# Two-layer mean-aggregation graph kernel: each chunk of 125 edges counted into its own strip of 14 destinations, instead of two chunks into one strip of 24

## The chip, the cores and the metric

The kernel runs on one core of one Trainium2 chip. The time is the device time of one execution in microseconds (us), the median of the runs. PE is TensorE, DVE is VectorE, ACT is ScalarE, POOL is GpSimd, SP is SyncE, whose queue issues the DMAs.

## The reference

```python
deg = segment_sum(ones, dst, N);  deg_inv = 1 / max(deg, 1)
def layer(h, Ws, Wn, b):
    agg = segment_sum(h[src], dst, N)
    return h @ Ws + (agg * deg_inv[:, None]) @ Wn + b
h = relu(layer(x, Ws0, Wn0, b0))
out = layernorm(x + layer(h, Ws1, Wn1, b1))
```

x is 1250 x 1024 in float32, the four weights are 1024 x 1024, and there are 40000 edges. dst is sorted; it is drawn as 1250 times the square of a uniform number, so low destinations have many edges (1104 edges go to destination 0) and the last ones about 16 each. src is uniform.

## The kernel before

The gather and the sum over edges are replaced by a dense count matrix A: A[source, destination] is the number of edges between the two, and every sum over neighbours is a matrix product with A. A is held as unsigned 16-bit counts, 128 partitions (source modulo 128) by 10 blocks (source divided by 128) by 1280 destinations.

**How A is counted.** The edges are cut into NG = 160 groups of 250 (GE), each of CK = 2 chunks of 125 edges (one edge per partition). For each chunk DVE makes two one-hot tiles (`onehots`, lines 1163 to 1173): `lohot`, 125 x 128, which marks each edge's source modulo 128, and `qhot`, 125 x 240, which marks its source block and its destination's offset from the base of the group: 10 blocks times WIN = 24 destinations. PE multiplies them (`count`, lines 582 to 591): two matmuls, one per chunk, add up in one PSUM bank. ACT copies the 128 x 240 counts as 16-bit numbers into a stage (`take`, lines 854 to 860). POOL adds the stage to A at the group's base (`add`, lines 499 to 506), as 128 x 10 x 12 int32 words, two counts a word.

**What bounds the lead of one engine over the next.** The one-hots have HOT = 8 slots, PSUM has RING = 4 banks for the counts, and the stage has RING = 4 slots. So `count` of group s waits for the copy of group s-4, and `take` of s waits for the addition of s-4: PE can be at most 8 groups ahead of POOL. Each `add` waits for the addition before it, since strips can overlap. The bases stand in a small table; POOL loads eight of them into registers at a time (line 510).

**What the counting lies among.** PE does not count alone. `panel` (lines 641 to 673) computes x @ Wn0 for ten tiles t of 128 nodes with 48 matmuls of 512 columns each, and from t = 1 on counts 8 groups a tile, one before each 6 matmuls. ACT and DVE turn each finished tile into a high and a low half-precision part (lines 921 and 1245). `self_part` (lines 690 to 700) then computes x @ Ws0, 24 matmuls of 420 (or 410) columns for each feature block f and third n. Block 1 carries 8 groups, blocks 2 to 7 carry 72 groups, 12 per third, so one group for each 6 matmuls. Block 0's last third carries the last 8 groups, one for each 3 matmuls, and its other two thirds (48 matmuls) carry none. After them PE waits for `A_ready`: DVE has waited until POOL has added all 160 groups and has turned A from 16-bit integers into half-precision numbers (line 1342). Everything behind, degrees (line 750), neighbour products (line 736) and the second layer, needs A.

**Other work of the helpers in this stage.** ACT and DVE split Ws0 into high and low parts: `split` (line 886) on ACT after some of its `take`s, `low_part` (line 316) on DVE, and for the first three of eight pieces `low_ws0` (lines 521 and 524) on POOL, once after groups 31, 39 and 47. Each piece's high part waits for the low part before it. All engines run their queues in the order of the code.

**The table of bases** (lines 1099 to 1145) is made at the start by DVE: the smallest and largest destination of each group; the base is the smallest rounded down to an even number. From them come flags that choose between one pass over the edges (every group fits its strip, fewer than SAME = 7 groups go to one destination alone, and the order is right) and a general path of NWIN passes over all edges, one per strip of WIN destinations.

Of the kernel before, what the change touches and what calls it, by code (L numbers as in the profile page):

```python
# [6 lines left out]
ALU = mybir.AluOpType  # L7
ACT = mybir.ActivationFunctionType
AX = mybir.AxisListType
F32 = mybir.dt.float32  # L10
# [6 lines left out]
P = 128  # L17
WIN = 24
# [6 lines left out]
def gnn_kernel(nc, x, src, dst, Wn0, Ws0, b0, Wn1, Ws1, b1, out):  # L25
# [9 lines left out]
    GE = CK * EP  # L35
    NG = E // GE
# [3 lines left out]
    assert TP == P and NWIN * WIN <= NPAD and D == P * KT and E == GE * NG and HD <= 512 and HN <= 512  # L40
# [7 lines left out]
    NR = NG // GR  # L48
    GT = 8
# [42 lines left out]
    with ExitStack() as ctx:  # L92
        def sb(name, shape, dt):
            return ctx.enter_context(nc.sbuf_tensor(name, shape, dt))

        def sem(name):
            return ctx.enter_context(nc.semaphore(name))
# [9 lines left out]
        basebc = sb("basebc", [P, NG], F32)  # L107
        base_i = sb("base_i", [1, NG], I32)
# [12 lines left out]
        SG = sb("SG", [P, 2, GR], F32)  # L121
# [16 lines left out]
        stage = scratch[:, QH:QH + RING * HN].bitcast(U16).rearrange("p (s j w) -> p s j w", s=RING, j=JT)  # L138
        stage32 = scratch[:, QH:QH + RING * HN].bitcast(I32).rearrange("p (s j w) -> p s j w", s=RING, j=JT)
# [88 lines left out]
        counts_copied = sem("counts_copied")  # L228
        counts_added = sem("counts_added")
# [148 lines left out]
        def apart(eng):  # L378

            eng.sem_inc(passed, 1)  # L380
# [96 lines left out]
        def _(pool):  # L477
# [21 lines left out]
            def add(s, r, first, base):  # L499

                if not first:
                    pool.wait_ge(counts_added, s)
                pool.wait_ge(counts_copied, s + 1)
                apart(pool)
                a = A32[0:TP, :, bass.ds(base, WIN // 2)]
                pool.tensor_tensor(a, a, stage32[0:TP, r], ALU.add).then_inc(counts_added, 1)  # L506

            def adds(i):

                _, bases = nc.values_load_multi_w_load_instructions(  # L510
                    base_i[0:1, bass.ds(LOT * i, LOT)], engines=[pool.engine], min_val=0,
                    max_val=(NPAD - WIN) // 2, skip_runtime_bounds_check_because="clamped where it is computed")
                for r in range(LOT):
                    add(LOT * i + r, r % RING, isinstance(i, int) and i == 0 and r == 0, bases[r])
# [30 lines left out]
            with pool.If(nwin > 1):  # L545
                with pool.Fori(1, nwin) as w:
                    with pool.Fori(0, NG // RING) as i:
                        for r in range(RING):
                            add(w * NG + RING * i + r, r, False, w * (WIN // 2))
# [18 lines left out]
        def _(pe):  # L568

            pe.wait_ge(consts_ready, 2)  # L570
            for t in range(2):
                pe.wait_ge(edges_float, t + 1)
                for b in range(GR * CK):
# [5 lines left out]
            pe.matmul(ps[:, 5, 0:2 * NG], ones[0:NR, :], eb.rearrange("p a g h -> p (a g h)"), start=True,  # L579
                      stop=True).then_inc(edges_spread, 1)  # L580
# [510 lines left out]
        def _(dve):  # L1091
# [12 lines left out]
            rows = ef[:, 0, :].rearrange("p (h e) -> p h e", h=GR)  # L1104
            least, top = SG[0:NR, 0], SG[0:NR, 1]
# [3 lines left out]
            for m in range(2):  # L1109
                for h in range(GR):  # L1110
                    ins = dve.tensor_scalar(eb[:, m, :, h], ident[0:NR, 0:NR], SG[0:NR, m, h:h + 1], None, ALU.mult)
            ins.then_inc(edges_diag, 1)
# [3 lines left out]
            srcp = ps[0:EP, 7, 0:GR * CK * NR].rearrange("p (k g) -> p k g", k=GR * CK)  # L1116
            dstp = ps[0:EP, 6, 0:GR * CK * NR].rearrange("p (k g) -> p k g", k=GR * CK)
            dve.tensor_copy(dv, dstp)
            link(dve.tensor_scalar(lov, srcp, 1.0 / TP, 0.5 / TP - 0.5, ALU.mult, ALU.add))
            R = 1.5 * 2.0 ** 23  # L1120
# [4 lines left out]
            link(dve.tensor_copy(lt[:, 0:2].rearrange("p a g -> p (a g)"), ps[:, 5, 0:2 * NG]))  # L1125
            least, top = lt[:, 0], lt[:, 1]

            base = basebc[:]
            link(dve.tensor_scalar(base, least, 0.5, -0.25, ALU.mult, ALU.add))
            dve.tensor_tensor(gflag, top, least, ALU.is_equal)  # L1130
            link(dve.tensor_scalar(base, base, R, -R, ALU.add, ALU.add))
            dve.tensor_reduce(fl[:, 1:2], gflag, AX.X, ALU.add)
            link(dve.tensor_scalar(base, base, 2.0, float(NPAD - WIN), ALU.mult, ALU.min))
            link(dve.tensor_tensor(gflag, top, base, ALU.subtract))
            link(dve.tensor_reduce(fl[:, 0:1], gflag, AX.X, ALU.max))
            link(dve.tensor_tensor(gflag[:, 1:NG], top[:, 0:NG - 1], least[:, 1:NG], ALU.is_gt))
            link(dve.tensor_reduce(fl[:, 2:3], gflag[:, 1:NG], AX.X, ALU.max))

            dve.tensor_scalar(fl[:, 3:4], fl[:, 0:1], float(WIN), None, ALU.is_lt)
            link(dve.tensor_scalar(fl[:, 4:5], fl[:, 1:2], float(SAME), None, ALU.is_lt))  # L1140
            link(dve.tensor_tensor(fl[:, 5:6], fl[:, 3:4], fl[:, 4:5], ALU.mult))
            link(dve.tensor_tensor(fl[:, 6:7], fl[:, 5:6], fl[:, 2:3], ALU.is_gt))
            dve.tensor_scalar(nwin_i[0:1, 0:1], fl[0:1, 6:7], -float(NWIN - 1), float(NWIN), ALU.mult, ALU.add)
            link(dve.tensor_scalar(base, base, fl[:, 6:7], None, ALU.mult))
            dve.tensor_scalar(base_i[:], basebc[0:1], 0.5, None, ALU.mult).then_inc(table_ready, 1)

            def find_q(step):

                bb = basebc[0:EP].rearrange("p (g h c) -> p h c g", h=GR, c=1).to_broadcast([EP, GR, CK, NR])
                qv = q[0:EP]  # L1150
                step(dve.tensor_tensor(qv.rearrange("p (h c) g -> p h c g", h=GR),
                                       dv.rearrange("p (h c) g -> p h c g", h=GR), bb, ALU.subtract))
# [463 lines left out]
```

## Time and profile before

| | us |
|---|---|
| median of the runs | 660.97 |
| all runs | 660.38, 660.97, 836.02 |
| span of the profiled execution, first to last instruction | 658.7 |
| PE busy in that span | 621.9 |
| DVE busy | 481.7 |
| ACT busy | 291.8 |
| POOL busy | 120.0 |

The span is 2.3 us shorter than the median. A matmul's duration in the trace is its time through the array, so matmuls overlap, and the cost of one in a row of them is the spacing of starts. The start of an instruction, minus the end of the one before it on its engine, is the engine's idle time; what ended it stands in square brackets in the timeline.

### The profile page before, as it was taken

Reading aid. Unit: us, or ns where it says so; the run is one execution under the profiler, and the core shown is the slowest. Engines: PE = TensorE matmul, PEld = TensorE weight load, DVE = VectorE, ACT = ScalarE, POOL = GpSimd, SP = SyncE. Lnnn points to the kernel's source line nnn. Section 1 sums busy time; section 2 is a strip of 40 time slices with the busy share of each in tenths; the row PEclk is TensorE's granted clock in tenths of the full one; section 3 lists DMA queues with packets and bytes.
Section 4 is the critical chain, followed back from the end, with each engine's and each line's share of the span. In section 5 each row is a group of like instructions: output and inputs, shape, how many; then the busy total and the mean of one; then the engine's idle time right before and its main releaser. Section 6 shows DMA issues by size and latency. Waiting matters only on the chain.

```text
span 658.7 us, 10999 instructions
## 1 busy us (share of the span) xinstructions
PE 621.9 (94%) x3288; PEld 324.3 (49%) x3288; DVE 481.7 (73%) x1195; ACT 291.8 (44%) x528; POOL 120.0 (18%) x199
## 2 busy tenths in 40 slices
PE   4789999998999999999999799999999999999994
PEld 3645545544666666655555444444444444444442
DVE  7898688868877777459799986664366689676743
ACT  6674634344344444315767545443232212255542
POOL 4002327532233333300000000000042232000000
PEclk9799999999999999999999999999999999999998
DMA  8705000000000000044544000000345431611111
GB/s 326 261 32 224 1 2 0 0 1 1 0 1 1 0 0 0 2 161 138 186 155 128 34 0 1 0 2 1 107 181 192 165 148 53 237 65 64 66 65 56
DMA packets 14991, 50.35 MB, mean 76 GB/s; under 512 B 2488, under 2 KB 2648, under 8 KB 14944
## 3 DMA queue, kind: packets, MB, share of 16 engines
q1 hardware_dynamic: 14944, 49.77, 21.1%
q8 instruction: 24, 0.39, 0.3%
q14 instruction: 23, 0.19, 0.1%
HBM read 40.45 MB, written 9.31 MB: 76 GB/s over the span
## 4 chain that ended last, share of the span: by engine, by line
PE 73%; DVE 17%; DMA 3%; ACT 3%; issue 2%; SPq 1%; DVEq 0%; ACTq 0%
PE ps L794 24%; PE ps L697 15%; PE ps L831 13%; PE ps L669 13%; PE ps L588 5%; DMA ws<-in_L_gnn_W_neigh 2%; DVE xz L1409 2%; DVE scratch L1360 2%; DVE hmx L1353 1%; DVE wn L316 1%; DVE scratch L1367 1%; DVE wn L1417 1%; DVE table L1433 1%; PE ps L750 1%; SPq L390 1%
## 5 line engine op out<-in xcount | busy, mean ns | idle before, releaser
L794 PE MATMUL ps<-xz,wn 128*128 128x512 f16 x600 | 133.6, 382 | 5.9 <-DVE wn L1417 4.0
L669 PE MATMUL ps<-wn,xz 128*128 128x512 f16 x480 | 115.0, 378 | 2.8 <-DVE wn L316 1.4
L697 PE MATMUL ps<-xz,ws 128*128 128x420 f16 (+1 forms) x576 | 116.1, 339 | 0.0
L859 ACT ACTIVATE scratch<-ps 128x240 uint16<-128x240 f32 x160 | 58.6, 370 | 113.7 <-PE ps L588 112.1
L1169 DVE TENSOR_SCALAR lohot<-iota_lo,table 125x128 f16<-125x128 f16 x320 | 89.8, 281 | 25.1 <-PE ps L588 24.7
L506 POOL TENSOR_TENSOR A<-A,scratch 128x120 int32 x160 | 73.5, 459 | 181.8 <-ACT scratch L859 176.2
L1171 DVE TENSOR_SCALAR scratch<-iota_q,table 125x240 f16<-125x240 f16 x320 | 105.1, 328 | 0.3 <-issue 0.3
L794 PEld LDWEIGHTS ps<-xz,wn 128*128 128x128 f16 x600 | 58.9, 98 | 78.1 <-issue 8.2
L736 PE MATMUL ps<-A,zh 128*128 128x420 f16 (+1 forms) x480 | 84.7, 340 | 0.0
L831 PE MATMUL ps<-wn,A 128*128 128x512 f16 x200 | 75.8, 379 | 0.0
L831 PE MATMUL ps<-ws,A 128*128 128x512 f16 x200 | 75.8, 379 | 0.0
L697 PEld LDWEIGHTS ps<-xz,ws 128*128 (+1 forms) x576 | 55.7, 97 | 33.2 <-ACT scratch L859 0.3
L669 PEld LDWEIGHTS ps<-wn,xz 128*128 128x128 f16 (+1 forms) x480 | 46.4, 97 | 44.9 <-DVE xz L1197 1.8
L736 PEld LDWEIGHTS ps<-A,zh 128*128 (+1 forms) x480 | 46.9, 98 | 37.6
L588 PE MATMUL ps<-scratch,lohot 125*128 125x240 f16 x320 | 58.5, 265 | 4.0 <-DVE scratch L1171 3.1
L562 POOL TENSOR_TENSOR scratch<-scratch,zh 128x1024 f32<-128x1024 f32 x10 | 26.0, 2608 | 155.0 <-DMA scratch<-in_x 155.0
L794 PE MATMUL ps<-ws,wn 128*128 128x512 f16 x240 | 53.4, 379 | 0.3 <-ACT scratch L1051 0.3
L588 PEld LDWEIGHTS ps<-scratch,lohot 125*128 125x128 f16 x320 | 31.1, 98 | 35.1 <-DVE scratch L1171 4.2
L794 PEld LDWEIGHTS ps<-ws,wn 128*128 128x128 f16 x240 | 23.4, 98 | 28.9 <-issue 0.8
L968 ACT ACTIVATE zh<-scratch,b0h 128x420 f32<-128x420 f32 (+1 forms) x24 | 15.3, 639 | 44.8 <-DVE scratch L1367 22.4
L1522 DVE SCALAR_TENSOR_TENSOR scratch<-ps,dinvT,scratch 128x512 f32<-128x512 f32 x20 | 14.2, 745 | 24.2 <-POOL scratch L562 22.0
L831 PEld LDWEIGHTS ps<-wn,A 128*128 128x128 f16 x200 | 19.6, 98 | 23.6
(193 smaller groups left out, 664.0 us busy)
## 6 DMA issues: line engine op xcount, KB each, us to landing
ws<-in_L_gnn_W_neigh SPq DMA_DIRECT2D x16, 512.0 KB, 4.4
zh<-in_x SPq DMA_DIRECT2D x9, 512.0 KB, 7.6
scratch<-in_x SPq DMA_DIRECT2D x9, 512.0 KB, 3.3
ws<-in_L_gnn_W_neigh SPq DMA_DIRECT2D x4, 1024.0 KB, 16.7
ws<-in_L_gnn_W_self SPq DMA_DIRECT2D x4, 1024.0 KB, 8.8
ws<-in_L_gnn_W_self SPq DMA_DIRECT2D x8, 512.0 KB, 3.6
wn<-in_L_gnn_W_self SPq DMA_DIRECT2D x8, 512.0 KB, 4.7
partial<-scratch SPq DMA_DIRECT2D x8, 512.0 KB, 3.1
```

Source lines behind the costliest of these rows:

```text
L506: pool.tensor_tensor(a, a, stage32[0:TP, r], ALU.add).then_inc(counts_added, 1)
L562: pool.tensor_tensor(xres[n % 2], xres[n % 2], b1bc, ALU.add).then_inc(xb_ready, 1)
L588: ins = pe.matmul(ps[0:TP, 8 - banks + r, 0:HN], lohot[0:EP, slot, k, :], qhot[0:EP, slot, k, :], start=(k == 0), stop=(k == CK - 1))
L669: ins = pe.matmul(ps[0:TP, 2 * r + half, :], lhs(a, k, t), w[:, k, b, half * HD:(half + 1) * HD], start=(k == 0 and a == 0 and b == 0), st ...
L697: ins = pe.matmul(ps[:, b, 0:CH[n]], ws[:, k, a, bass.ds(f * P, P)], xT[h][:, k, CO[n]:CO[n] + CH[n]], start=(k == 0 and a == 0 and h == 0 ...
L736: ins = pe.matmul(ps[:, n, 0:CH[n]], z[a], AF[0:TP, j, CO[n]:CO[n] + CH[n]], start=(j == 0 and a == 0 and not with_rest), stop=(j == JT - ...
L794: ins = pe.matmul(ps[:, b, :], slot[:, k, a, :], Tm[m][:, k, w, :], start=(m in (1, 2, 5) and k == 0 and a == 0 and w == 0), stop=(k == HK ...
L831: ins = pe.matmul(ps[0:TP, g + half, :], AF[0:TP, j, t * TP:(t + 1) * TP], z1[b][:, j, half * HD:(half + 1) * HD], start=(j == 0 and b == ...
L859: act.activation(stage[0:TP, r], ps[0:TP, 8 - banks + r % banks, 0:HN].rearrange("p (j w) -> p j w", j=JT), ACT.Copy).then_inc(counts_copi ...
L968: act.activation(H[f][:, CO[n]:CO[n] + CH[n]], pre[:, n, 0:CH[n]], ACT.Relu, bias=b0h[:, f:f + 1]).then_inc(h32_ready, 1)
L1169: dve.tensor_scalar(lohot[0:EP, r, k, :], iota_lo[0:EP, :], lo[0:EP, b, bass.ds(row, 1)], None, ALU.is_equal)
L1171: ins = dve.tensor_scalar(qhot[0:EP, r, k, :], iota_q[0:EP, :], q[0:EP, b, bass.ds(row, 1)], None, ALU.is_equal)
```

## The change

WIN becomes 14, and each chunk keeps a strip and a base of its own. The two matmuls of a group no longer add up: they write two neighbouring pieces of 140 columns of one PSUM bank. ACT copies both at once (280 columns). POOL adds them one after the other, at two bases, each 128 x 10 x 7 words; the second waits for the first through a new semaphore, `first_added`. POOL loads eight bases for each four groups. The one-hot `qhot` is 140 wide. The table holds 320 bases; some of the flags are now computed before the values are spread over the partitions. The one-pass path asks that each chunk fits 14 destinations.

```diff
-WIN = 24
+WIN = 14
@@ count @@
-                    ins = pe.matmul(ps[0:TP, 8 - banks + r, 0:HN], lohot[0:EP, slot, k, :],
-                                    qhot[0:EP, slot, k, :],
-                                    start=(k == 0), stop=(k == CK - 1))
+                    ins = pe.matmul(ps[0:TP, 8 - banks + r, k * HN:(k + 1) * HN], lohot[0:EP, slot, k, :],
+                                    qhot[0:EP, slot, k, :], start=True, stop=True)
@@ take @@
-                act.activation(stage[0:TP, r], ps[0:TP, 8 - banks + r % banks, 0:HN].rearrange("p (j w) -> p j w", j=JT),
+                act.activation(stage[0:TP, r], 
+                               ps[0:TP, 8 - banks + r % banks, 0:CK * HN].rearrange("p (c j w) -> p c j w", c=CK, j=JT),
                                ACT.Copy).then_inc(counts_copied, 1)
@@ add and adds @@
-            def add(s, r, first, base):
+            def add(s, r, first, bases):
 
                 if not first:
                     pool.wait_ge(counts_added, s)
                 pool.wait_ge(counts_copied, s + 1)
-                apart(pool)
-                a = A32[0:TP, :, bass.ds(base, WIN // 2)]
-                pool.tensor_tensor(a, a, stage32[0:TP, r], ALU.add).then_inc(counts_added, 1)
+                for k in range(CK):
+                    if k:
+                        pool.wait_ge(first_added, s + 1)
+                    apart(pool)
+                    a = A32[0:TP, :, bass.ds(bases[k], WIN // 2)]
+                    pool.tensor_tensor(a, a, stage32[0:TP, r, k], ALU.add).then_inc(
+                        counts_added if k == CK - 1 else first_added, 1)
 
             def adds(i):
 
-                _, bases = nc.values_load_multi_w_load_instructions(
-                    base_i[0:1, bass.ds(LOT * i, LOT)], engines=[pool.engine], min_val=0,
-                    max_val=(NPAD - WIN) // 2, skip_runtime_bounds_check_because="clamped where it is computed")
                 for r in range(LOT):
-                    add(LOT * i + r, r % RING, isinstance(i, int) and i == 0 and r == 0, bases[r])
+                    if r % RING == 0:
+                        _, bases = nc.values_load_multi_w_load_instructions(
+                            base_i[0:1, bass.ds(CK * (LOT * i + r), CK * RING)], engines=[pool.engine], min_val=0,
+                            max_val=(NPAD - WIN) // 2,
+                            skip_runtime_bounds_check_because="clamped where it is computed")
+                    add(LOT * i + r, r % RING, isinstance(i, int) and i == 0 and r == 0,
+                        bases[CK * (r % RING):CK * (r % RING + 1)])
@@ the table: DVE @@
+            dve.tensor_tensor(flags[:, 0:GR], top.rearrange("p (h c) -> p h c", c=CK)[:, :, CK - 1],
+                              least.rearrange("p (h c) -> p h c", c=CK)[:, :, 0], ALU.is_equal)
+            link(dve.tensor_scalar(low_even, least, 0.5, -0.25, ALU.mult, ALU.add))
+            dve.tensor_tensor(flags[:, GR + GC:GR + 2 * GC - 1], top[:, 0:GC - 1], least[:, 1:GC], ALU.is_gt)
...
+            link(dve.tensor_scalar(low_even, low_even, 2.0, float(NPAD - WIN), ALU.mult, ALU.min))
+            dve.scalar_tensor_tensor(flags[:, GR:GR + GC], top, -float(WIN), low_even, ALU.add, ALU.is_ge)
...
-            link(dve.tensor_copy(lt[:, 0:2].rearrange("p a g -> p (a g)"), ps[:, 5, 0:2 * NG]))
...
+            link(dve.tensor_copy(ltab, ps[:, 5, 0:SPREAD]))
...
+            link(dve.scalar_tensor_tensor(fl[:, 6:7], fl[:, 0:1], float(SAME), fl[:, 4:5], ALU.is_lt, ALU.mult))
```

On POOL, in the loop that adds groups 48 to 159 (order of the instructions, with what each waits for; ISA and REGISTER_ALU are short instructions of its sequencer), before:

```order
L542 ISA
L510 TENSOR_LOAD base_i
L503 REGISTER_ALU [waits counts_added]
L506 ISA [waits counts_copied]
L506 TENSOR_TENSOR A<-A,scratch 128x10x12
L503 REGISTER_ALU [waits counts_added]
L506 ISA [waits counts_copied]
L506 TENSOR_TENSOR A<-A,scratch 128x10x12
```

and now:

```order
L553 ISA
L520 TENSOR_LOAD base_i
L507 REGISTER_ALU [waits counts_added]
L513 ISA [waits counts_copied]
L513 TENSOR_TENSOR A<-A,scratch 128x10x7
L513 ISA [waits first_added]
L513 TENSOR_TENSOR A<-A,scratch 128x10x7
L507 REGISTER_ALU [waits counts_added]
L513 ISA [waits counts_copied]
L513 TENSOR_TENSOR A<-A,scratch 128x10x7
L513 ISA [waits first_added]
L513 TENSOR_TENSOR A<-A,scratch 128x10x7
```

Each group now has two additions in a chain, the second behind a wait for the first, where it had one.

On PE, in the products of the loop over feature blocks 2 to 7 (ps is PSUM, xz and ws hold x and Ws0), before:

```order
L697 MATMUL ps<-xz,ws 128x420 x6
L584 REGISTER_ALU
L588 MATMUL ps<-scratch,lohot 128x240 [waits counts_copied,onehots_made]
L588 MATMUL ps<-scratch,lohot 128x240
L697 MATMUL ps<-xz,ws 128x420 x6
```

and now:

```order
L706 MATMUL ps<-xz,ws 128x420 x6
L594 REGISTER_ALU
L598 MATMUL ps<-scratch,lohot 128x140 [waits counts_copied,onehots_made]
L598 MATMUL ps<-scratch,lohot 128x140
L706 MATMUL ps<-xz,ws 128x420 x6
```

Nothing moves on PE: the two counting matmuls have 140 columns in place of 240, in the same place and behind the same waits.

## Rows read from the trace of the kernel before

**Rows 1.** The page: its span, and PE's busy time

```profile
span 658.7 us, 10999 instructions
...
PE 621.9 (94%) x3288; PEld 324.3 (49%) x3288; DVE 481.7 (73%) x1195; ACT 291.8 (44%) x528; POOL 120.0 (18%) x199
```

**Rows 2.** Windows: stretch, its length, busy time (instructions) of each engine

```profile
88.00:147.00 59.00, 59.00 (x316) 30.42 (x314) 48.50 (x170) 23.55 (x49) 29.88 (x46) 1.00 0.00 1
147.00:167.50 20.50, 16.87 (x90) 8.34 (x89) 17.45 (x62) 8.85 (x15) 5.99 (x11) 1.00 0.00 1
...
179.50:270.00 90.50, 90.50 (x575) 55.74 (x574) 67.96 (x286) 37.34 (x90) 31.95 (x72) 1.00 0.00 1
270.00:283.50 13.50, 13.50 (x83) 7.78 (x82) 3.49 (x1) 2.72 (x8) 3.50 (x8) 1.00 0.01 2
```

**Rows 3.** The page's costliest groups: the counting's instructions on each engine

```profile
L859 ACT ACTIVATE scratch<-ps 128x240 uint16<-128x240 f32 x160 | 58.6, 370 | 113.7 <-PE ps L588 112.1
...
L506 POOL TENSOR_TENSOR A<-A,scratch 128x120 int32 x160 | 73.5, 459 | 181.8 <-ACT scratch L859 176.2
L1171 DVE TENSOR_SCALAR scratch<-iota_q,table 125x240 f16<-125x240 f16 x320 | 105.1, 328 | 0.3 <-issue 0.3
...
L588 PE MATMUL ps<-scratch,lohot 125*128 125x240 f16 x320 | 58.5, 265 | 4.0 <-DVE scratch L1171 3.1
```

**Rows 4.** Timeline, PE: one counting pair (start, duration, idle in brackets)

```profile
201.25 0.37 PE L588 MATMUL ps<-scratch,lohot 125*128 125x240 f16 x2
...
201.45 1.23 PE L697 MATMUL ps<-xz,ws 128*128 128x420 f16 x6
```

**Rows 5.** Timeline, PE: sixteen matmuls of 128 columns in a row

```profile
26.93 1.08 PE L600 MATMUL ps<-ws 128*128 128x128 bf16 x16
```

**Rows 6.** Timeline, POOL: one piece of Ws0 and the additions that piled up behind it

```profile
99.08 1.89 POOL L521 TENSOR_TENSOR ws<-ws,S 128x1024 f32 x1
101.27 2.13 POOL L524 TENSOR_TENSOR ws<-ws  x1 [0.29 <-POOL ws L521]
103.35 0.41 POOL L506 TENSOR_TENSOR A<-A,scratch 128x120 int32 x1
104.09 0.44 POOL L506 TENSOR_TENSOR A<-A,scratch 128x120 int32 x1 [0.33 <-POOL A L506]
```

**Rows 7.** Timeline, POOL: the first two additions

```profile
56.26 0.51 POOL L506 TENSOR_TENSOR A<-A,scratch 128x120 int32 x1 [48.02 <-ACT scratch L859]
57.05 0.48 POOL L506 TENSOR_TENSOR A<-A,scratch 128x120 int32 x1 [0.28 <-POOL A L506]
```

**Rows 8.** Single lines of the code: durations in ns, min/median/max

```profile
L506 POOL TENSOR_TENSOR A<-A,scratch x160: 403/442/948, 56.3 to 275.8; 128x120 int32 x160
...
L562 POOL TENSOR_TENSOR scratch<-scratch,zh x10: 2342/2690/2846, 481.0 to 547.3; 128x1024 f32<-128x1024 f32 x10
...
L510 POOLq TENSOR_LOAD <-base_i x20: 562/567/597, 18.3 to 269.6; - x20
```

**Rows 9.** Timeline, DVE, beside the addition at 103.35

```profile
103.37 0.47 DVE L1171 TENSOR_SCALAR scratch<-iota_q,table 125x240 f16<-125x240 f16 x1
103.76 0.24 DVE L1169 TENSOR_SCALAR lohot<-iota_lo,table 125x128 f16<-125x128 f16 x1
103.92 0.27 DVE L1171 TENSOR_SCALAR scratch<-iota_q,table 125x240 f16<-125x240 f16 x1
```

**Rows 10.** Timeline, all engines: from the last addition to the first use of A

```profile
275.82 0.44 POOL L506 TENSOR_TENSOR A<-A,scratch 128x120 int32 x1 [0.33 <-POOL A L506]
276.97 3.49 DVE L1342 CAST A<-A 128x12800 f16<-128x12800 uint16 x1 [7.50 <-POOL A L506]
...
283.45 5.57 PE L750 MATMUL ps<-A,ones 128*128 128x420 f16 x30
```

**Rows 11.** Start of the program: timeline of PE

```profile
17.64 1.06 PE L616 MATMUL ps<-ident,zh 128*128 128x128 f32 x8 [1.69 <-DVE base_i L1145]
```

**Rows 12.** The chain of work that ended last, its first long piece

```profile
7.91 15.71 DMA ws<-in_L_gnn_W_neigh
```

More of the change, by code:

```diff
@@ L39, in gnn_kernel @@
     HN = JT * WIN
-    assert TP == P and NWIN * WIN <= NPAD and D == P * KT and E == GE * NG and HD <= 512 and HN <= 512
+    NB = NG * CK
+    assert TP == P and NWIN * WIN <= NPAD and D == P * KT and E == GE * NG and HD <= 512 and CK * HN <= 512
     CH = [420, 420, N - 840]
@@ L578, in _ @@
             pe.wait_ge(edges_diag, 1)
-            pe.matmul(ps[:, 5, 0:2 * NG], ones[0:NR, :], eb.rearrange("p a g h -> p (a g h)"), start=True,
-                      stop=True).then_inc(edges_spread, 1)
+            pe.matmul(ps[:, 5, 0:SPREAD], ones[0:NR, :], eb, start=True, stop=True).then_inc(edges_spread, 1)
             def count(s, r, slot, banks):
@@ L1103, in _ @@
             dve.wait_ge(edges_float, 2)
-            rows = ef[:, 0, :].rearrange("p (h e) -> p h e", h=GR)
-            least, top = SG[0:NR, 0], SG[0:NR, 1]
+            rows = ef[:, 0, :].rearrange("p (h e) -> p h e", h=GC)
+            least, top, low_even = SG[0:NR, 0], SG[0:NR, 1], SG[0:NR, 2]
+            flags = eb[:, (GC + 2) * NR:SPREAD]
+            R = 1.5 * 2.0 ** 23
             link(dve.tensor_reduce(least, rows, AX.X, ALU.min))
             link(dve.tensor_reduce(top, rows, AX.X, ALU.max))
-            dve.wait_ge(consts_ready, 2)
@@ new lines, in _ @@
+            dve.tensor_tensor(flags[:, GR + GC:GR + 2 * GC - 1], top[:, 0:GC - 1], least[:, 1:GC], ALU.is_gt)
+            link(dve.tensor_scalar(low_even, low_even, R, -R, ALU.add, ALU.add))
+            link(dve.tensor_scalar(low_even, low_even, 2.0, float(NPAD - WIN), ALU.mult, ALU.min))
+            dve.scalar_tensor_tensor(flags[:, GR:GR + GC], top, -float(WIN), low_even, ALU.add, ALU.is_ge)
+            dve.wait_ge(consts_ready, 2)
+            for h in range(GC):
+                dve.tensor_scalar(eb[:, 0:GC * NR].rearrange("p (g h) -> p g h", h=GC)[:, :, h], ident[0:NR, 0:NR],
+                                  low_even[:, h:h + 1], None, ALU.mult)
@@ L1134, in _ @@
[L1134 to L1141, printed above, removed]
@@ L1142, in _ @@
-            link(dve.tensor_tensor(fl[:, 6:7], fl[:, 5:6], fl[:, 2:3], ALU.is_gt))
+            link(dve.tensor_copy(ltab, ps[:, 5, 0:SPREAD]))
+            first_of_row, last_of_row = ltab[:, GC * NR:(GC + 1) * NR], ltab[:, (GC + 1) * NR:(GC + 2) * NR]
+            total = ltab[:, (GC + 2) * NR:SPREAD]
+            dve.tensor_reduce(fl[:, 0:1], total[:, 0:GR], AX.X, ALU.add)
+            link(dve.tensor_tensor(gflag[:, 1:NR], last_of_row[:, 0:NR - 1], first_of_row[:, 1:NR], ALU.is_gt))
+            dve.tensor_reduce(fl[:, 1:2], total[:, GR:GR + 2 * GC - 1], AX.X, ALU.add)
@@ L1143, in _ @@
+            link(dve.tensor_reduce(fl[:, 2:3], gflag[:, 1:NR], AX.X, ALU.max))
+            link(dve.tensor_tensor(fl[:, 3:4], fl[:, 1:2], fl[:, 2:3], ALU.add))
+            link(dve.tensor_scalar(fl[:, 4:5], fl[:, 3:4], 0.5, None, ALU.is_lt))
+            link(dve.scalar_tensor_tensor(fl[:, 6:7], fl[:, 0:1], float(SAME), fl[:, 4:5], ALU.is_lt, ALU.mult))
             dve.tensor_scalar(nwin_i[0:1, 0:1], fl[0:1, 6:7], -float(NWIN - 1), float(NWIN), ALU.mult, ALU.add)
-            link(dve.tensor_scalar(base, base, fl[:, 6:7], None, ALU.mult))
+            link(dve.tensor_scalar(basebc[:], ltab[:, 0:NB], fl[:, 6:7], None, ALU.mult))
```

45 lines of the change are left out of this document (19 added, 26 removed).

## The prediction

> **What bounds the kernel now.** I read the page's totals first, then busy time by stage, then the counting's instructions one engine after the other. PE is busy for 621.9 of the 658.7 us of the span [rows 1]. In the stages that count it is never idle between 88 and 147 us nor between 179.5 and 270 us; only around 147 to 167.5 us does it lose 3.6 us, where ACT and DVE hand the pieces of Ws0 to each other [rows 2]. So today a counting matmul costs its full PE time, and the helpers' time costs nothing as long as they keep up. The reader should see who has room: in 179.5 to 270 us, 72 groups at 1.257 us each, POOL is busy for 31.95 us, which looks like two thirds idle. That is the figure to distrust. POOL's additions are linked, each waiting for the one before, and a link costs idle time too. That shows only where additions piled up: behind a piece of Ws0, one starts 0.74 us after the other, 0.41 of it busy, 0.33 the link [rows 6].
>
> **PE: what is removed.** Two counting matmuls of 240 columns take 0.20 us of the row (201.25 to 201.45) [rows 4], 0.102 each, which is their 240 columns at 2.4 GHz, the level that a granted clock of 1.00 [rows 2] means. With 140 columns the same rate gives 0.060. The nearest row for short matmuls, each with its own weights, is sixteen of 128 columns in 1.08 us, 0.067 each [rows 5]. I take 0.063 for 140 columns: a group saves 0.077 us, and 160 groups 12.3 us. That is the most the change can bring: nothing else on PE changes. (At 0.060 to 0.073 each, 9 to 13 us.) The Trainium skill ("TensorE: Matmul & The Clock Gate", Back-to-back issue gap) gives about 81 ns for a sustained weight load and matmul of 128 columns. By it a group would save some 0.04 us and the whole 6 us; the trace's 0.067 speaks against it, and I don't use it.
>
> **ACT and DVE.** ACT copies 280 columns in place of 240: 370 ns [rows 3] become an estimated 410, with room (23.55 of 59 us busy) [rows 2]: nothing. DVE's wide one-hot starts its successor 0.19 us later (an estimate from its 0.03 us longer duration), the narrow one of 128 columns 0.16 us, both in free steps [rows 9]; with 140 columns it is near the narrow one, so a group saves 0.05 us. Against that, DVE stands still while POOL adds: the one-hot started at 103.37 let the next start only at 103.76, when the addition of 103.35 ended [rows 6, 9]. Now two one-hots of a group are held, for about 0.34 us each, and two are free: 0.68 + 0.33 = 1.01 us a group against PE's 1.18. It still fits. The Trainium skill ("SBUF — State Buffer") calls this pair of ports an exclusive lock held for the whole instruction; the trace agrees (0.39 us held against 0.16 to 0.19 free). By a shared bandwidth instead, DVE would have more room, and the sum would be the same.
>
> **POOL: what is added.** One addition of 120 words becomes two of 70. From 120 words (least 403 ns) to 1024 (least 2342 ns) a word costs 2.145 ns [rows 8], so the median of 442 ns becomes 442 - 50 x 2.145 = 335 ns. The second addition is linked to the first. One link costs 0.33 us in the loops, with a register instruction in it, and 0.28 us without [rows 6, 7]; a group now has one of each. Term by term, for a group when POOL is behind:
> - two additions, 2 x 0.335 = 0.67 us;
> - two links, 0.33 + 0.28 = 0.61 us;
> - a load of bases (567 ns on the sequencer [rows 8]) after every four groups instead of eight. It runs beside the last addition and its link (0.335 + 0.33 us), and an estimated 0.12 us sticks out: 0.03 us a group;
> - an addition that comes after 0.28 us meets a one-hot under way and waits for it: 0.48 and 0.51 us in place of 0.442 [rows 7], 0.04 us a group.
>
> That is 1.35 us a group, against 0.74 before and against the 1.18 us (1.257 - 0.077) at which PE now wants to run. POOL becomes the bound in the long stage; with a lead of 8 groups PE is held only later, and then all the time.
>
> **The sum**, as POOL's own chain. It starts at 56.26 us [rows 7] and would hardly pause:
> - 160 groups x 1.35 = 216.0 us;
> - three pieces of Ws0, each 103.35 - 99.08 = 4.27 us [rows 6]: 12.8 us;
> - less the last link: its end comes at 56.3 + 216.0 + 12.8 - 0.3 = 284.8 us, where it was 276.3 (275.82 + 0.44);
> - DVE's cast starts 0.71 us after it and takes 3.49 [rows 10], and PE follows 0.1 later: A is used at 289.1 us, where it was 283.45.
>
> Before, the cast was over at 280.5, 3 us before PE came for A: the 48 matmuls that count nothing covered it. Now PE waits. Everything behind the first use of A is unchanged and shifts by 289.1 - 283.45 = +5.6 us. PE's 12.3 us are spent on waits, and more: at the ring from 88 us on (about 12 us), and for A at the end (8 groups behind are 10.8 us, and 4.3 for the cast, against 9.35 us from PE's last counting to its need of A: about 6 us). From 658.7 the span becomes 664.3; the runs lie 2.3 us above the span, so 660.97 + 5.6 = 666.6. I take 667.
>
> Ends of the terms: additions at the minimum, 403 - 107 = 296 ns, and no collision, no late load: 0.59 + 0.61 = 1.20 us a group. On the other side the words of a cheaper slope (1.89 us for 1024 [rows 6], some 1.65 ns a word from the 403 on) give 442 - 83 = 0.36 us, with both additions colliding by 0.05 and the load late by 0.2 us in four groups: 0.82 + 0.61 + 0.05 = 1.48 us. Runs of 7 words instead of 12 may cost something that no row shows. Break-even is where POOL's chain ends as PE wants A before: (283.45 - 4.3 + 0.3 - 56.3 - 12.8) / 160 = 1.315 us a group. Each 0.01 us is 1.6 us of time.
>
> **The table at the start.** DVE makes six small operations and two 80 x 80 ones more before the bases are spread, and about nine of 160 columns fewer behind it. PE waits 1.69 us for the table [rows 11], but the chain runs through the first loads of weights until 7.91 + 15.71 = 23.6 us [rows 12], 6 us after. I cost it at nothing. If the table came 2 us later that cover would still hold; without it, it would be those 2 us.
>
> **Rivals.**
> - *A: POOL keeps up, and PE's gain comes through.* At about 1.22 us a group POOL's chain ends at 268 us, PE is the bound in 88 to 270 us, and PE's 12.3 us are saved there. The last 8 groups come 0.65 us apart (three matmuls, half of 1.257 - 0.20, and a pair of 0.126) and POOL needs 0.57 us more for each: it ends 4.6 us later behind PE than before, which uses up the 3 us of cover and 1.6 us more. 12.3 - 1.6, less some 2 us in 147 to 167.5 us where PE isn't the bound: about 8 to 9 us faster, 652. For it: the fastest additions are 403 ns and POOL looks idle for two thirds. Against it: the links, and 442 as the median.
> - *B: slower, by POOL's link and collisions.* If a group costs 1.45 us, each 0.01 over the forecast's 1.35 is 1.6 us: +16, 683. It is one mechanism: an addition and a one-hot each wait for the other's end, and with twice as many additions they meet twice as often. It decides (over 2% slower) from 1.40 us a group on. For it: of POOL's rows the mean is 459 and not 442 [rows 3], and ACT, held by POOL, also holds up the pieces of Ws0. Against it: one-hots of 0.16 us leave little to collide with.
> - *C: a chunk doesn't fit 14 destinations,* and the general path runs 90 passes over all edges, at over a millisecond. From the drawn edges, the largest offset of a destination from its chunk's base is 9, and 6 groups go to one destination alone, under the 7 allowed. So hardly.
>
> **How the numbers follow.** Forecast (POOL at 1.27 to 1.39 us a group, 655 to 673 us) 0.50; A 0.26; B 0.22; others, C among them, 0.02. A measurement of this kernel can tell 2% from no change, that is 647.8 and 674.2 us. Faster by more needs all of PE's gain at its upper bound and no wait for A: 0.03. Slower by more is B and a little of the forecast's upper edge: 0.23. The rest, 0.74, is the same. The range leaves out the outer half of B and the best of A: 653 to 680.
>
> **What would show it.** Counting pairs spaced 0.12 to 0.13 us on PE. POOL's additions 0.30 to 0.36 us, in pairs 0.6 us apart, a group every 1.35 us without a break from about 190 us on. In the stage of 179.5 to 270 us PE idle before counting matmuls, released by ACT's copy, itself held by POOL. PE idle before line 759 (the degrees), released by the cast. Wrong would be the first use of A before 283 us, or PE busy without a gap up to it.

## The result, and the profile after

The changed kernel takes 672.86 us (median of 4 runs, 671.79 to 673.57) against 661.1 us for the kernel before on the same chip: ratio 1.0164, 95% interval 1.0134 to 1.0194 (the quotient of the two medians is 1.018). It is slower by 11.8 us, within the 2% that counted as the same. One of the four runs of the kernel before took 836.02 us and is left out of the ratio; without it the median is 660.97 us.

The page of the changed kernel, its totals and the counting's groups, answers to [rows 1, 3]:

```profile
span 671.9 us, 11517 instructions
...
PE 618.5 (92%) x3288; PEld 312.9 (47%) x3288; DVE 470.9 (70%) x1197; ACT 294.7 (44%) x528; POOL 157.0 (23%) x359
...
L513 POOL TENSOR_TENSOR A<-A,scratch 128x70 int32 x320 | 111.4, 348 | 157.0 <-POOL A L513 78.6
...
L868 ACT ACTIVATE scratch<-ps 128x280 uint16<-128x280 f32 x160 | 63.8, 403 | 126.9 <-POOL A L513 67.7
...
L1183 DVE TENSOR_SCALAR scratch<-iota_q,table 125x140 f16<-125x140 f16 x320 | 88.5, 277 | 0.2 <-issue 0.2
...
L598 PE MATMUL ps<-scratch,lohot 125*128 125x140 f16 x320 | 45.8, 226 | 15.6 <-DVE scratch L1183 6.8
```

PE, DVE and POOL spend less on each instruction, ACT a little more on its wider copy, and POOL is still busy for only 23%. What turned round is who waits for whom. ACT's copy waited for PE before (112.1 us, [rows 3]); now it waits most for POOL, and POOL for its own last addition. The waits of the changed kernel (us in total, times, longest):

```profile
POOL A L513 <- POOL A L513: 78.6, 271, 0.9
...
ACT scratch L868 <- POOL A L513: 67.7, 72, 4.8
```

The windows answer to [rows 2]; the last three divide the tail where its pace changes:

```profile
88.00:147.00 59.00, 55.16 (x309) 27.03 (x307) 45.95 (x164) 22.73 (x47) 36.65 (x77) 1.00 0.00 1
147.00:167.50 20.50, 14.96 (x73) 6.75 (x73) 15.04 (x52) 9.47 (x15) 11.55 (x26) 0.92 0.00 1
182.00:280.00 98.00, 92.15 (x604) 50.88 (x601) 60.46 (x284) 39.58 (x93) 48.59 (x145) 1.00 0.00 1
280.00:286.00 6.00, 1.47 (x6) 0.62 (x6) 0.00 (x0) 1.61 (x4) 3.00 (x10) 0.78 0.01 3
286.00:292.00 6.00, 6.00 (x24) 2.81 (x23) 2.09 (x1) 0.00 (x0) 1.80 (x6) 0.65 0.01 3
292.00:298.00 6.00, 6.00 (x36) 3.29 (x35) 1.57 (x2) 0.00 (x0) 0.00 (x0) 1.00 0.17 36
```

PE was never idle in 88 to 147 us and in 179.5 to 270 us; now it loses 3.8 us in the one and 5.9 us in 182 to 280, stands still for most of 280 to 286, and then runs at a mean granted clock of 0.65. The tail, in the timeline of all engines, answers to [rows 10]:

```profile
284.59 11.44 PE L706 MATMUL ps<-xz,ws 128*128 128x420 f16 x48 [4.53 <-ACT scratch L868]
...
288.88 0.32 POOL L513 TENSOR_TENSOR A<-A,scratch 128x70 int32 x1 [0.25 <-POOL A L513]
289.91 3.50 DVE L1354 CAST A<-A 128x12800 f16<-128x12800 uint16 x1 [20.07 <-POOL A L513]
295.86 1.41 PE L759 MATMUL ps<-A,ones 128*128 128x420 f16 x7
```

POOL's last addition ends 12.9 us later than before, A is ready at 293.4, and the degrees start at 295.86 where they started at 283.45: +12.4 us. Behind them little changes (671.9 - 295.9 = 376.0 us; before 375.2). So nearly the whole loss arises ahead of the degrees. (It is 12.4 us there and 11.8 in the medians; the profiled execution of the changed kernel, 673.57 us, is its slowest.)

### The profile page after: what moved, and what is told of

Its sections match the earlier page's. It is cut to its first block, busy times and chain, and to the rows that moved or that the text cites. A ratio compares the mean times of both kernels' runs of the same rounds, so it can differ in the third digit from the quotient of the medians.

```text
span 671.9 us, 11517 instructions
## 1 busy us (share of the span) xinstructions
PE 618.5 (92%) x3288; PEld 312.9 (47%) x3288; DVE 470.9 (70%) x1197; ACT 294.7 (44%) x528; POOL 157.0 (23%) x359
## 4 chain that ended last, share of the span: by engine, by line
PE 57%; DVE 16%; issue 8%; POOL 8%; ACT 4%; POOLq 3%; DMA 1%; ACTq 0%; DVEq 0%
PE ps L803 24%; PE ps L840 13%; PE ps L678 9%; POOL A L513 7%; PE ps L706 7%; DVE xz L1421 2%; PE ps L598 2%; DVE scratch L1372 2%; DVE wn L320 1%; DVE hmx L1365 1%; DVE xz L1209 1%; DVE scratch L1379 1%; POOLq L520 1%; ACT ws L896 1%; DVE table L1445 1%
## 5 line engine op out<-in xcount | busy, mean ns | idle before, releaser
L513 POOL TENSOR_TENSOR A<-A,scratch 128x70 int32 x320 | 111.4, 348 | 157.0 <-POOL A L513 78.6
L868 ACT ACTIVATE scratch<-ps 128x280 uint16<-128x280 f32 x160 | 63.8, 403 | 126.9 <-POOL A L513 67.7
L1183 DVE TENSOR_SCALAR scratch<-iota_q,table 125x140 f16<-125x140 f16 x320 | 88.5, 277 | 0.2 <-issue 0.2
L706 PEld LDWEIGHTS ps<-xz,ws 128*128 (+1 forms) x576 | 53.5, 99 | 38.6 <-ACT scratch L868 4.9
L678 PEld LDWEIGHTS ps<-wn,xz 128*128 128x128 f16 (+1 forms) x480 | 44.6, 98 | 44.9 <-issue 3.0
L598 PE MATMUL ps<-scratch,lohot 125*128 125x140 f16 x320 | 45.8, 226 | 15.6 <-DVE scratch L1183 6.8
L598 PEld LDWEIGHTS ps<-scratch,lohot 125*128 125x128 f16 x320 | 28.5, 98 | 53.2 <-DVE scratch L1183 15.0
L840 PEld LDWEIGHTS ps<-ws,A 128*128 128x128 f16 x200 | 19.6, 98 | 23.6
```

The lines of the kernel that those rows point to most:

```text
L513: pool.tensor_tensor(a, a, stage32[0:TP, r, k], ALU.add).then_inc(counts_added if k == CK - 1 else first_added, 1)
L598: ins = pe.matmul(ps[0:TP, 8 - banks + r, k * HN:(k + 1) * HN], lohot[0:EP, slot, k, :], qhot[0:EP, slot, k, :], start=True, stop=True)
L678: ins = pe.matmul(ps[0:TP, 2 * r + half, :], lhs(a, k, t), w[:, k, b, half * HD:(half + 1) * HD], start=(k == 0 and a == 0 and b == 0), st ...
L706: ins = pe.matmul(ps[:, b, 0:CH[n]], ws[:, k, a, bass.ds(f * P, P)], xT[h][:, k, CO[n]:CO[n] + CH[n]], start=(k == 0 and a == 0 and h == 0 ...
L840: ins = pe.matmul(ps[0:TP, g + half, :], AF[0:TP, j, t * TP:(t + 1) * TP], z1[b][:, j, half * HD:(half + 1) * HD], start=(j == 0 and b == ...
L1183: ins = dve.tensor_scalar(qhot[0:EP, r, k, :], iota_q[0:EP, :], q[0:EP, b, bass.ds(row, 1)], None, ALU.is_equal)
```

## What a group costs on POOL

The timeline of POOL in the long stage (start, duration, idle in brackets):

```profile
245.99 0.33 POOL L513 TENSOR_TENSOR A<-A,scratch 128x70 int32 x1 [0.25 <-POOL A L513]
247.19 0.32 POOL L513 TENSOR_TENSOR A<-A,scratch 128x70 int32 x1 [0.87 <-ACT scratch L868]
247.76 0.33 POOL L513 TENSOR_TENSOR A<-A,scratch 128x70 int32 x1 [0.25 <-POOL A L513]
248.42 0.32 POOL L513 TENSOR_TENSOR A<-A,scratch 128x70 int32 x1 [0.33 <-POOL A L513]
...
251.44 0.32 POOL L513 TENSOR_TENSOR A<-A,scratch 128x70 int32 x1 [0.25 <-POOL A L513]
252.40 0.32 POOL L513 TENSOR_TENSOR A<-A,scratch 128x70 int32 x1 [0.64 <-ACT scratch L868]
```

Within a group the link costs 0.25 us, from one group to the next 0.33. In front of every fourth group stands the load of eight bases: the gap is 0.64 us in the middle of the loop and 0.87 at its turn. ACT is named there as the releaser, but its copy had long been done; what came last is POOL's own queue. The load, read for line 520 in two short windows (its duration in ns, then its start in us):

```profile
L520 POOLq TENSOR_LOAD <-base_i x1: 562/562/562, 251.5 to 251.5; - x1
...
L520 POOLq TENSOR_LOAD <-base_i x1: 567/567/567, 246.3 to 246.3; - x1
```

In mid-loop it starts with the addition before it (251.5), ends at 252.07, and the next addition starts 0.33 us behind it: the load hides under the addition, but not under the link, which comes again behind it. At the turn it starts only at 246.3, when the addition of 245.99 ends, so nothing hides it, and the same 0.33 follows. The first additions of groups 80 and 152 are 97.30 us apart (182.19 and 279.49), 1.351 us a group.

## The experiments

The comparisons are with the kernel before on the same chip, as ratio with its 95% interval. "Us a group" is the spacing of POOL's first additions from group 80 to group 152 (1.263 before, 1.351 after); where POOL keeps up, it is PE's pace. "Deg" is the start of the degrees in the profiled execution (283.45 before, 295.86 after).

| kernel | median us (range) | ratio | us a group | deg |
|---|---|---|---|---|
| one addition a group | 649.33 (647.12 to 649.54) | 0.981 (0.978 to 0.984) | 1.184 | 271.4 |
| two additions, no link | 650.57 (650.12 to 651.64) | 0.984 (0.982 to 0.987) | 1.185 | 272.4 |
| before, addition in two halves | 670.5 (670.2 to 671.05) | 1.014 (1.012 to 1.016) | 1.313 | 292.6 |
| before, strip of 18 | 653.88 (653.61 to 655.03) | 0.990 (0.987 to 0.992) | 1.217 | 276.4 |
| strips of 10 | 662.24 (660.11 to 663.2) | 1.001 (1.000 to 1.002) | 1.284 | 285.0 |
| 16 bases a load | 675.34 (673.65 to 676.45) | 1.022 (1.020 to 1.024) | 1.386 | 296.5 |
| block 0 released early | 672.61 (671.67 to 673.39) | 1.017 (1.015 to 1.018) | 1.36 | 293.7 |
| strips of 10, 16 bases, early | 661.95 (659.57 to 664.11) | 1.000 (0.999 to 1.002) | 1.30 | 283.3 |
| early, and PE's pause filled | 669.36 (669.0 to 669.96) | 1.012 (1.011 to 1.013) | 1.358 | 293.5 |
| strips of 10, early, filled | 658.77 (658.06 to 659.74) | 0.996 (0.995 to 0.997) | 1.284 | 283.6 |

### Is it POOL? One addition a group

```diff
-                for k in range(CK):
-                    if k:
-                        pool.wait_ge(first_added, s + 1)
-                    apart(pool)
...
+                apart(pool)
+                a = A32[0:TP, :, bass.ds(bases[0], WIN // 2)]
+                pool.tensor_tensor(a, a, stage32[0:TP, r, 0], ALU.add).then_inc(counts_added, 1)
```

> The changed kernel, with the second chunk's strip never added to A (half of the edges are left out of the counts; everything else is done). Theory, POOL's chain of linked additions is the bound: with one addition of 70 words a group POOL needs about 0.33 + 0.33 = 0.66 us, keeps up, and PE's narrower matmuls show in full: 648 to 653 us. Rival, the narrow matmuls bring nothing because of their weight loads: it stays at 660 or above. Rival, DVE's one-hots or ACT's wider copy are the bound: it stays near 670.

Measured: 649.33 us, with half of the edges left out of A. One window of 180 to 265 us shows PE without a gap:

```profile
180.00:265.00 85.00, 85.00 (x578) 51.00 (x577) 49.77 (x265) 39.35 (x91) 27.46 (x75) 1.00 0.00 1
```

All of PE's gain is there (661.26 - 649.33 = 11.9 us; the prediction's term is 12.3), and nothing else of the change costs anything that can be seen: not the wider copy, not the table.

### Link or port? As many additions, without the link

The second addition writes its sum to a place of its own in place of A, and waits for nothing of POOL. The next group's first addition waits only for the first one before it, so both links of a group are gone.

```diff
-                    if k:
-                        pool.wait_ge(first_added, s + 1)
...
+                    else:
+                        pool.tensor_tensor(dump[0:TP, r], stage32[0:TP, r, k], stage32[0:TP, r, k], ALU.add).then_inc(
+                            counts_added, 1)
```

> The changed kernel with as many additions of the same size on POOL, but the second of each group goes to a place of its own that nothing reads (the second chunk is left out of A), so it needs no wait for the first, and the next group's first waits only for the first. Theory, the links are what costs: a group takes POOL about two busy times, 0.65 to 0.80 us, it keeps up, and the time falls to that of the kernel with one addition, 648 to 654 us. Rival, the additions' busy time and their hold on DVE's port cost: 320 additions hold DVE as before, and the time stays at 667 to 673 us.

Measured: 650.57 us, 1.2 us over one addition a group. The timeline of POOL:

```profile
242.31 0.39 POOL L515 TENSOR_TENSOR A<-A,scratch 128x70 int32 x1 [0.36 <-ACT scratch L872]
242.66 0.29 POOL L517 TENSOR_TENSOR scratch<-scratch 128x70 int32<-128x70 int32 x1
243.48 0.39 POOL L515 TENSOR_TENSOR A<-A,scratch 128x70 int32 x1 [0.52 <-ACT scratch L872]
```

The second starts 0.35 us behind the first's start in place of 0.57, and POOL again waits for ACT. DVE meets twice the additions of the kernel with one, and it costs 1.2 us in all. What the change pays for is the chain, not the ports that DVE and POOL share. (A second addition in place in A may run a little longer, 0.32 for 0.29 us.)

### The split alone: the old strip, added in two halves

```diff
+                for k in range(2):
+                    if k:
+                        pool.wait_ge(first_added, s + 1)
...
+                    a = A32[0:TP, 5 * k:5 * k + 5, bass.ds(base, WIN // 2)]
```

> The kernel before, with each group's addition done in two linked halves, 5 source blocks of 12 words each (60 words). PE, ACT and DVE have the work of the kernel before, the result is the same. Theory, POOL's chain: two additions of 0.31, links of 0.25 and 0.33, collisions and loads 0.06 to 0.09, so 1.27 to 1.30 us a group, over PE's 1.257: slower than the kernel before, 666 to 672 us, with PE waiting around 136 to 165 us and at the end. Rival, what costs is PE's side or the wider copy: no change, 660 to 662 us.

Measured: 670.5 us, +9.2. PE does exactly the work of before, POOL adds exactly as many words, and most of the change's loss is there, with the same tail: a pause of PE of 4.39 us, and behind it the 48 matmuls in 10.8 us. Its timeline:

```profile
240.50 0.31 POOL L510 TENSOR_TENSOR A<-A,scratch 128x60 int32 x1 [0.26 <-POOL A L510]
241.14 0.33 POOL L510 TENSOR_TENSOR A<-A,scratch 128x60 int32 x1 [0.33 <-ACT scratch L864]
```

A linked piece of 60 words takes 0.31 to 0.33 us where 120 took 0.44: halving the words saves a quarter, and each piece brings a gap. (The second line names ACT, but its gap is the link's 0.33 us.)

### Fewer words: strips of 10, and a narrower single strip

The first sets WIN = 10 in the changed kernel, the second WIN = 18 in the kernel before.

```diff
-WIN = 14
+WIN = 10
```

> The changed kernel with strips of 10 destinations (the largest offset in these chunks is 9): additions of 50 words, matmuls of 100 columns, copies of 200. Theory: each addition is 20 words x 2.1 ns = 0.043 us shorter, 0.086 a group, so POOL takes 1.26 us instead of 1.35; over 80 groups 7 us, and some more around 130 to 165 us: 661 to 666 us. Rival, additions have a floor near 0.33 us: 671 to 673. PE gains little of its own, as its weights take some 0.06 us.

> The kernel before with a strip of 18 destinations for the group of two chunks (the largest offset in these edges is 17). One addition of 90 words a group, matmuls of 180 columns. Theory: PE saves 2 x (0.102 - 0.078) = 0.048 us a group, 7.7 us in all, and no helper gets more to do: 652 to 655 us, faster than both kernels. Rival, a matmul with its own weight load has a floor near 0.08 or above: 655 to 658 us.

Measured: 662.24 us and 653.88 us. Additions of 50 words take 307 ns in the mean, those of 90 words 400 ns:

```profile
L513 POOL TENSOR_TENSOR A<-A,scratch 128x50 int32 x320 | 98.4, 307 | 159.5 <-ACT scratch L868 83.7
```

```profile
L506 POOL TENSOR_TENSOR A<-A,scratch 128x90 int32 x160 | 64.0, 400 | 184.2 <-ACT scratch L859 177.8
```

With strips of 10 an addition is 0.041 us shorter, and POOL's period falls by 0.067 us, to 1.284: two additions save 0.08, and the loads, beside shorter additions, stick out a little more. That is below the prediction's break-even of 1.315, and the time is back at that of before. With one strip of 18 there is one link a group, PE is busy in every microsecond from 182 to 265, and the kernel beats both by 7.4 us and 19 us. It keeps the old code; that every group of these edges fits 18 destinations is a property of these edges.

### The load: 16 bases at once

```diff
-                    if r % RING == 0:
...
+                _, bases = nc.values_load_multi_w_load_instructions(
+                    base_i[0:1, bass.ds(CK * LOT * i, CK * LOT)], engines=[pool.engine], min_val=0,
```

> The changed kernel, with the bases loaded sixteen at a time, once in eight groups as before the change. In the trace of the changed kernel the link that holds a load is 0.63 to 0.64 us in place of 0.33 where POOL is behind. Theory: 20 loads less, some 15 of them where POOL is behind, 0.31 us each: POOL's chain ends 4 to 6 us earlier, 667 to 669.5 us. Rival, the load is hidden by additions already: 672 to 673 us.

Measured: 675.34 us, slower and not faster. The load (line 518, the profile's single-line view) and the addition behind it:

```profile
L518 POOLq TENSOR_LOAD <-base_i x9: 1050/1052/1054, 179.7 to 268.7; - x9
```

```profile
246.04 0.33 POOL L513 TENSOR_TENSOR A<-A,scratch 128x70 int32 x1 [0.25 <-POOL A L513]
247.78 0.37 POOL L513 TENSOR_TENSOR A<-A,scratch 128x70 int32 x1 [1.41 <-ACT scratch L867]
```

Eight registers take 0.566 us and sixteen 1.052: 61 ns each and some 80 ns once. My expectation took the load for a fixed cost. Here every load stands at the loop's turn, where it starts only as the addition before it ends (246.3, the addition ended at 246.37), so nothing hides it; of the two short loads the one in mid-loop hides beside an addition. In eight groups 1.41 - 0.33 = 1.08 us stick out, in the changed kernel 0.31 + 0.54 = 0.85.

### The tail: block 0 released early

PE's wait for all 160 copies, ahead of the 48 matmuls that count nothing, becomes a wait for the copies that free the two banks they write.

```diff
-            pe.wait_ge(counts_copied, nwin * NG)
             for n in range(2):
+                pe.wait_ge(counts_copied, NG - 3 + n)
                 self_part(0, n, SELF[n], 0, 0, 0)
```

> The changed kernel, with PE's last two thirds of block 0, which count nothing, waiting only for the copy that empties the bank each is to write (group 156, then 157) and not for the last copy (group 159). Theory: PE starts them 3 groups of 1.22 us earlier, its pause is shorter, and the stretch of 6 us in which its granted clock was at 0.65 shrinks or goes; A is then what ends the wait, at about the same time as now (293.4), 2.4 us before its first use in the changed kernel: 670 to 671.5 us. Rival, the clock and the wait for the last copies don't matter: 672 to 673.5.

Measured: 672.61 us, no gain. The timeline of PE, and windows from 288 us on:

```profile
293.69 8.32 PE L760 MATMUL ps<-A,ones 128*128 128x420 f16 x30 [3.99 <-DVE A L1355]
```

```profile
290.00:292.00 2.00, 0.00 (x0) 0.00 (x0) 1.99 (x1) 0.00 (x0) 0.00 (x0) 1.00 0.52 145
292.00:294.00 2.00, 0.31 (x1) 0.13 (x2) 1.51 (x1) 0.00 (x0) 0.00 (x0) 0.61 1.06 360
294.00:296.00 2.00, 2.00 (x7) 0.91 (x6) 0.00 (x0) 0.00 (x0) 0.00 (x0) 0.50 0.99 332
296.00:298.00 2.00, 2.00 (x7) 0.90 (x6) 0.59 (x1) 0.00 (x0) 0.00 (x0) 0.50 0.99 389
```

The degrees start 2.2 us earlier, as expected. But the pause, 4.0 us, now stands ahead of them, and behind it the granted clock is 0.50, the level of 1.2 GHz: the 30 matmuls take 8.32 us in place of 5.57 [rows 10]. The half clock moved with the pause and took back the gain. That a pause can have this price could be read before: in the kernel before, PE waits 3.98 us for DVE in the second layer, and behind that wait twelve matmuls take 4.44 us where fourteen soon take 3.19:

```profile
377.53 4.44 PE L794 MATMUL ps<-xz,wn 128*128 128x512 f16 x12 [3.98 <-DVE wn L1417]
...
382.03 3.19 PE L794 MATMUL ps<-xz,wn 128*128 128x512 f16 x14
```

```profile
378.00:382.00 4.00, 4.00 (x13) 1.69 (x12) 3.96 (x9) 1.89 (x3) 0.00 (x0) 0.57 0.00 0
```

The next kernel has the same tail, with strips of 10 and 16 bases a load:

> The three together: strips of 10, sixteen bases a load, the early start of the parts that count nothing. Theory: POOL 1.22 us a group against PE's 1.18: 655 to 660 us, better than the kernel before but no better than one strip of 18 a group (653.9), as POOL still has two links a group. Rival: the gains overlap, 661 or more.

It missed too (661.95 us), for the two reasons just shown: gaps of 1.45 us at the loads, and a pause of 3.24 us with the half clock behind it (the degrees' 30 matmuls take 7.07 us).

### Is it the pause? Filled with matmuls that nobody reads

```diff
+                if n == 0:
+                    pe.wait_ge(counts_copied, NG)
+                    for g in range(24):
+                        pe.matmul(ps[:, 7, 0:CH[0]], ws[:, g % KT, 0, 0:P], xT[0][:, g % KT, 0:CH[0]],
+                                  start=True, stop=True)
```

> The kernel of e5_early_part (block 0's two last thirds wait for the copies of groups 157 and 158 only), and between those two thirds 24 more matmuls of 420 columns, whose results nobody reads, in the bank of the last group's counts (they wait for all 160 copies). They fill the 4 us for which PE stood idle for A; POOL's chain is not touched. Theory 1, the half clock comes from PE's pause: without the pause the granted clock stays at 1.00 through the degrees, whose 30 matmuls take 5.57 us again in place of 8.32; the degrees start at 293.7 us as in e5, the span is about 669.0 us and the median about 669.8 us (ratio about 1.0125), 2.8 us under e5. Rival: the clock falls there for another reason (the weight loads and DVE's cast at the same time, or something that comes with the end of the counting): the windows behind 292 us show 0.5 to 0.6 again, and the median stays at 672.6 us.

> Strips of 10 in place of 14 (e6_strip10), the early wait and 20 matmuls that fill the pause; the loads of bases are left as in the changed kernel (8 registers each four groups). Theory: POOL's period is 1.28 us as in e6, its last addition ends at about 278.5 us, A is ready at about 282.8, and the degrees start at 282.9 where they started at 285.0; with no half clock behind it the rest is 375.3 us and the clock's loss within block 0 is gone: span 658.2 us, median about 659.3 us (ratio 0.997), 3 us under e6. Rival, as in e5: what is gained ahead of A is given back as half clock behind it, and the median is that of e6, 662.2 us.

Measured: 669.36 us and 658.77 us. The timeline of PE in the first, and a window behind the first use of A:

```profile
284.96 4.42 PE L736 MATMUL ps<-xz,ws 128*128 128x420 f16 x24
289.22 4.42 PE L706 MATMUL ps<-xz,ws 128*128 128x420 f16 x24
293.48 5.57 PE L765 MATMUL ps<-A,ones 128*128 128x420 f16 x30
```

```profile
294.00:298.00 4.00, 4.00 (x24) 2.19 (x23) 1.31 (x2) 0.00 (x0) 0.00 (x0) 1.00 0.85 281
```

The degrees start when they did without the fill, take 5.57 us again at a clock of 1.00, and the kernel is 3.2 us faster than the one that only waits. The two were compared with the kernel before on different chips; against it they lose 8.2 and 11.0 us, which makes the gain 2.8 us, as expected. Work that does nothing gains time here, because idling is followed by the half clock. The weight loads and DVE's cast are there in both, so the rival falls. With strips of 10 the gain is 3.5 us (3.0 against the kernel before), and that kernel is 0.4% faster than before.

Not all of these gains belong to the pause. In the ten other traces PE also stands idle once for 1.0 to 1.6 us, 275 to 279 us behind the degrees' start (1.45 us in the kernel before; the profile says only "issue"); in the two filled kernels this gap is missing, and no run shows why. It matters for the last comparison: strips of 10, filled, start the degrees at 283.6 us, no earlier than the kernel before (283.45), so what they gain over it lies behind the degrees and not in the counting.

## Why the prediction was right, and where it was wrong

- **PE, 0.063 us a matmul, 12.3 us in all.** Right. The timeline of PE has four matmuls of 140 columns in 0.25 us, and one addition a group brought 11.9 us.

```profile
55.93 0.41 PE L598 MATMUL ps<-scratch,lohot 125*128 125x140 f16 x4
56.18 1.03 PE L678 MATMUL ps<-wn,xz 128*128 128x512 f16 x4
```

- **ACT and DVE cost nothing.** Right: 403 ns a copy (estimate 410), and the kernels with one addition and without the link leave at most 1.2 us for the held ports.
- **1.35 us a group on POOL.** Right in the sum (1.351), by two errors that cancel. Two additions are 0.67 us, as forecast, with the collisions already in it (the forecast added 0.04 for them), and the link within a group is 0.25 and not 0.28. But the load was mis-sized: "It runs beside the last addition and its link" is wrong, it runs beside the addition alone, and at the turn beside nothing. It sticks out 0.31 us in mid-loop and 0.54 at the turn, 0.11 us a group where the prediction had 0.03.
- **POOL's chain "would hardly pause".** Wrong, and the first half of the miss. The chain started at 56.93 us and ended at 289.2, not at 284.8. The forecast gives 21.6 us to groups 64 to 80; they took from 154.65 to 182.19, 27.5 us. There POOL waits for ACT, and ACT for PE:

```profile
168.40 0.33 POOL L513 TENSOR_TENSOR A<-A,scratch 128x70 int32 x1 [1.52 <-ACT scratch L868]
169.43 0.40 ACT L868 ACTIVATE scratch<-ps 128x280 uint16<-128x280 f32 x1 [1.27 <-PE ps L598]
170.08 0.33 POOL L513 TENSOR_TENSOR A<-A,scratch 128x70 int32 x1 [0.77 <-ACT scratch L868]
```

  Block 1 carries eight groups (72 to 79) in 72 matmuls, so PE hands one over every 1.7 us, slower than POOL's 1.35: half of the 5.9 us. (Blocks 2 to 7 carry twelve each, four per third and not the twelve that the description of the kernel gives.) The other half is lost in groups 64 to 71, in the last tile of `panel`, among the pieces of Ws0. Both could be read before: there the first eight took from 149.31 to 165.67 us and the second eight from 165.67 to 179.52, and the kernel with one addition, where POOL keeps up, takes 28.8 us for the sixteen. Groups 48 to 64 lost 1.7 us more; five additions in 136 to 165 us are stretched to between 1.02 and 1.21 us. Each of them starts beside a `low_part` of DVE and ends 0.18 to 0.19 us behind it, as if it held them as POOL holds DVE's one-hots:

```profile
136.34 1.28 DVE L320 SCALAR_TENSOR_TENSOR ws<-ws,S 128x1024 f16<-128x1024 f32 x1 [2.75 <-ACT ws L896]
...
136.60 1.21 POOL L513 TENSOR_TENSOR A<-A,scratch 128x70 int32 x1 [0.63 <-ACT scratch L868]
```

  Elsewhere it was faster than forecast: 1.4 us up to group 24, 1.8 around the pieces of Ws0, 0.8 in the last eight groups, whose first load is already counted ahead of them and where DVE makes no more one-hots. With the 0.7 us of the later start: 0.7 + 5.9 + 1.7 + 0.1 - 1.4 - 1.8 - 0.8 = 4.4 us.
- **PE's wait "for A at the end".** A was ready 4.2 us behind POOL's last addition, as forecast. But PE was not at the place where the prediction had it, idle before the degrees (line 759): the trace shows no idle time there. Its 48 matmuls stood behind the wait for all 160 copies, so they started at 284.59 us, behind a wait of 4.53 us, and took 11.3 us in place of 8.5 (the same 48 in the filled kernel): at 8.5 they would have ended at 293.1, just ahead of A (293.4). The half clock behind the pause, less these 0.4 us, is the other 2.4 us. The prediction saw the waits and counted their length, not what they do to the clock.
- **The sum.** +5.6 us of the span were forecast; 5.6 + 4.4 + 2.4 = 12.4 us is what the degrees' start shows. So it missed two terms, both put at nothing: what the chain loses where it is not fed (5.9 us, 4.4 in the net), and what the clock costs (2.4 us). The direction, the engine and the place were right; the size is over twice the forecast's, inside its range.
- **Rivals.** A, that POOL keeps up, was priced at 652: the kernel with one addition, which meets its condition, took 649; the change doesn't meet it. B put the loss on collisions at 1.45 us a group; in groups 80 to 152 the additions' mean is 0.335 us and their median 0.326, so collisions lengthen a group by 0.02 us, and with the link gone twice the additions cost 1.2 us in all.

The half clock is shown as far as this: pause, half clock and loss moved together, and went together when the pause was filled. How long a pause must be isn't shown: in the changed kernel the clock stayed at 1.00 behind a pause of 2.61 us at 136 us and fell to 0.57 in 150 to 154 us, behind one of 3.00 us; with 16 bases a load it fell behind one of 1.51 us (0.61 in 272 to 276 us). What the fall at 150 us cost was not measured. Of the stretched additions in 136 to 165 us no experiment was made; that DVE causes them is read from timelines alone, the kernel before's among them, where five (0.87 to 0.95 us) lie beside a `low_part` too.

## What to carry to other kernels

An engine that is busy for a fifth of the time can be the bound, if its instructions are linked: count the distance from start to start of a linked pair, not busy time, and split an instruction in a chain only where that saves more elsewhere than the added gap and the half's fixed time. A chain's forecast must be held against the spacing of what feeds it, stage by stage, as well as against its own period. And where PE will wait some microseconds, add what the clock takes behind the wait, or give it something to do.

## What the runs showed of the hardware

- A linked addition starts 0.25 us after the end of the one before it, 0.33 with one more register instruction in between; unlinked, the next starts 0.35 us behind its start, while it still runs by the profile.
- The load of registers took 0.566 us for 8 and 1.052 us for 16, from which follow 61 ns for each and about 80 ns once as an estimate; the next linked addition starts 0.33 us behind it.
- Behind pauses of PE of 3.2 to 4.5 us ahead of the 48 matmuls or the degrees the granted clock was 0.50 for a few microseconds; there it stayed at 1.00 in the kernels whose pause was filled. It cost 2.75 us in the degrees of the kernel released early and as much in the 48 matmuls of the changed kernel.
